# The last chunk's outputs made by quarters of 16 steps, three of them within its own steps

### What does this kernel compute?

```python
xn = layernorm(x)
h = layernorm(xn) * ln_g + ln_b
h = h + conv3(h)                                  # depthwise over time
gate, input_gate = split(h @ gate_w.T + gate_b)
b = h * sigmoid(input_gate) @ B_w.T + B_b
c = h @ C_w.T + C_b
for t in range(2048):                             # state of 64 numbers per row
    s = layernorm(s @ A_bar + b[t]) * st_g + st_b
    ys[t] = c[t] * s
ssm = (ys @ D_w.T + D_b) * sigmoid(gate)
out = x + ssm * silu(xn @ W.T + xn @ V_r @ C.T + b_ffn)
```

### What does the change do?

The last chunk's part C is made in four quarters of 16 steps. Quarters 0, 1 and 2 stand at new places in iteration 31's own steps, quarter 3 follows the last step. The gate matmuls of iteration 31 move from places 30 to 45 to places 25 to 40. For the last chunk x is loaded by quarters into `xa`, sums go to `z`, and each quarter is stored by one transfer in place of eight for the chunk.

```diff
--- before.py
+++ after.py
@@ -75,8 +75,15 @@
 V_G = (49, 50, 53, 54, 57, 58, 61, 62)
 POOL_LN = range(33, 46)
 
-PE_GATE_LAST = range(30, 46)
-V_G_LAST = (37, 38, 41, 42, 49, 50, 53, 54)
+PE_GATE_LAST = range(25, 41)
+V_G_LAST = (30, 31, 34, 37, 38, 41, 42, 45)
+LAST = NC - 1
+PE_W_LAST = (42, 43, 53)
+PE_SSM_LAST = (48, 50, 57)
+PE_O_LAST = (52, 54, 61)
+V_YS_LAST = (46, 49, 56)
+V_SG_LAST = (50, 51, 52, 53, 59, 60)
+V_ADD_LAST = (54, 55, 57, 58, 62, 63)
 
 
 PE_HALO = (0, 0, 1, 1)
@@ -170,7 +177,8 @@
             stats_done mv_done mean_done var_done ln_done z_done zfill y_done halo_y t1_done conv_half xnorm_done xn_done xfill xnT_done
             ig_mm igs_done xg_done b_mm dT_done dfill dtok_done c_mm cT_done
             ffn_mm silu_done gate_mm gates_done g_done
-            wr_done wrfill sn_done ys_done ssm_mm sg_done ofill o_done""".split() + OUT + D_IN + W_IN
+            wr_done wrfill sn_done ys_done ssm_mm sg_done ofill o_done
+            last_x last_wr last_wT last_sn last_ys last_ssm last_sg last_o last_add last_out""".split() + OUT + D_IN + W_IN
         s = {n: sem(n) for n in names}
 
         vcol = {n: i for i, n in enumerate(VEC)}
@@ -239,6 +247,19 @@
                     return
 
 
+        def quarter(a, q):
+
+            return a.rearrange("p (b q t) -> p q b t", b=B, q=NQ)[:, q]
+
+        def of_rows(a):
+
+            return a.rearrange("p (b t) -> p b t", b=B)
+
+        last_p = LAST % 2
+        last_w = [banks[5 + q % 2] for q in range(NQ)]
+        last_ssm = [banks[4 + 3 * (q % 2)] for q in range(NQ)]
+        last_o = [banks[1 + q % 2] for q in range(NQ)]
+
         block = ctx.enter_context(nc.Block())
 
         @block.sync
@@ -302,6 +323,19 @@
                     sp.dma_start(out[BJ * j + h, bass.ds(c * CT, CT), :],
                                  o[CT * h:CT * h + CT, j, :]).then_inc(s[OUT[j]], 16)
 
+            def load_last_x():
+                wait_for(sp, "xn_done", NJ, LAST, NJ)
+                hold(sp)
+                for q in range(NQ):
+                    sp.dma_start(xa[:, q, :], x[:, CT * LAST + QT * q:CT * LAST + QT * (q + 1), :]
+                                 ).then_inc(s["last_x"], 16)
+
+            def send_last(q):
+                wait_for(sp, "last_add", 2, q, 2)
+                hold(sp)
+                sp.dma_start(out[:, CT * LAST + QT * q:CT * LAST + QT * (q + 1), :], z[:, q, :]
+                             ).then_inc(s["last_out"], 16)
+
             prefetch_xa(1)
 
             for q in range(NQ - 1):
@@ -315,6 +349,8 @@
                     send_d(i, NQ - 1)
                 if "A" in parts and (middle or i + 2 < NC):
                     prefetch_xa(i + 2)
+                if i == LAST:
+                    load_last_x()
                 if "F" in parts:
                     send_w(i, 0)
                     send_w(i, 1)
@@ -333,9 +369,14 @@
                 iteration(i, "ASFC", True)
             iteration(NC - 2, "AFC", False)
             iteration(NC - 1, "FC", False)
-            iteration(NC, "C", False)
+            send_last(0)
+            send_last(1)
+            send_w(LAST, NQ - 1)
+            send_last(2)
+            send_last(3)
             for name in OUT:
-                sp.wait_ge(s[name], 16 * BJ * NC)
+                sp.wait_ge(s[name], 16 * BJ * LAST)
+            sp.wait_ge(s["last_out"], 16 * NQ)
 
 
         @block.gpsimd
@@ -408,7 +449,6 @@
                 iteration(i, "ASFC")
             iteration(NC - 2, "AFC")
             iteration(NC - 1, "FC")
-            iteration(NC, "C")
 
 
         @block.scalar
@@ -626,7 +666,15 @@
                 iteration(i, i % 2, "ASFC")
             iteration(NC - 2, 0, "AFC")
             iteration(NC - 1, 1, "FC")
-            iteration(NC, 0, "C")
+            for q in range(NQ):
+                if q == 0:
+                    wait_for(act, "wrfill", 1, LAST, 0)
+                wait_for(act, W_IN[q], 16, LAST, 16)
+                a_(wr[:, q, 0:S], wtok[:, q, CD:CD + S], ACT.Copy,
+                   scale=wtok[:, q, CR:CR + 1]).then_inc(s["last_wr"], 1)
+                wait_for(act, "last_wT", 1, q, 1)
+                bank = last_w[q][0:S, 0:P]
+                a_(bank, bank, ACT.Identity, bias=sm("st_b"), scale=sm("st_g")).then_inc(s["last_sn"], 1)
 
 
         @block.vector
@@ -753,6 +801,35 @@
                 ins = V.tensor_tensor(o[:, j, part], tbank["o", j][:, part], xc[:, j, part], ALU.add)
                 if h:
                     ins.then_inc(s["o_done"], 1)
+
+            def last_states(q):
+                wait_for(dve, "last_sn", 1, q, 1)
+                if q == 0:
+                    wait_for(dve, "cT_done", 1, LAST, 1)
+                    wait_for(dve, "ssm_mm", KH, LAST, 0)
+                V.tensor_tensor(of_rows(ys[0:S, P * q:P * (q + 1)]), of_rows(last_w[q][0:S, 0:P]),
+                                quarter(cT[last_p][:], q), ALU.mult).then_inc(s["last_ys"], 1)
+
+            def last_gated(q, h):
+                if h == 0:
+                    wait_for(dve, "last_ssm", 1, q, 1)
+                    if q == 0:
+                        wait_for(dve, "g_done", KH, LAST, KH)
+                        wait_for(dve, "b_mm", 1, LAST, 1)
+                for m in range(2 * h, 2 * h + 2):
+                    ins = V.tensor_tensor(of_rows(xg[:, m, P * q:P * (q + 1)]),
+                                          of_rows(last_ssm[q][:, P * m:P * (m + 1)]),
+                                          quarter(G[last_p][:, m, :], q), ALU.mult)
+                ins.then_inc(s["last_sg"], 1)
+
+            def last_sum(q, h):
+                if h == 0:
+                    wait_for(dve, "last_o", 1, q, 1)
+                    if q == 0:
+                        dve.wait_ge(s["last_x"], 16 * NQ)
+                        wait_for(dve, "xfill", KH, LAST, KH)
+                part = slice(HH * h, HH * (h + 1))
+                V.tensor_tensor(z[:, q, part], last_o[q][:, part], xa[:, q, part], ALU.add).then_inc(s["last_add"], 1)
 
             def square_sum(i, t):
                 wait_for(dve, "w_ready", CT, i, t + 1)
@@ -914,6 +991,13 @@
                             gated_ssm(i - 1, *divmod(V_SG.index(t), 2), 1 - p)
                         if t in V_ADD:
                             add_x(i - 1, *divmod(V_ADD.index(t), 2))
+                    if i == LAST:
+                        if t in V_YS_LAST:
+                            last_states(V_YS_LAST.index(t))
+                        if t in V_SG_LAST:
+                            last_gated(*divmod(V_SG_LAST.index(t), 2))
+                        if t in V_ADD_LAST:
+                            last_sum(*divmod(V_ADD_LAST.index(t), 2))
 
             iteration(0, 0, "ASF")
             iteration(1, 1, "ASFC")
@@ -921,7 +1005,11 @@
                 iteration(i, i % 2, "ASFC")
             iteration(NC - 2, 0, "AFC")
             iteration(NC - 1, 1, "FC")
-            iteration(NC, 0, "C")
+            last_states(3)
+            for h in range(2):
+                last_gated(3, h)
+            for h in range(2):
+                last_sum(3, h)
 
 
         @block.tensor
@@ -1021,6 +1109,37 @@
                 wait_bank(pe, M_USERS, "ssm", m, i, middle)
                 mm(mbank["ssm", m][:], DT[:, P * m:P * m + P], ys[:],
                    start=True, stop=True).then_inc(s["ssm_mm"], 1)
+
+            def last_fill_w(q):
+                wait_for(pe, "last_wr", 1, q, 1)
+                if q == 0:
+                    wait_for(pe, "xg_done", KH, LAST, KH)
+                    wait_for(pe, "sg_done", KH, LAST, 0)
+                if q >= 2:
+                    wait_for(pe, "last_ys", 1, q - 2, 1)
+                tp(last_w[q][:, 0:P], wr[:, q, :], ident[:]).then_inc(s["last_wT"], 1)
+
+            def last_mm(q):
+                wait_for(pe, "last_ys", 1, q, 1)
+                if q < 2:
+                    wait_for(pe, "sg_done", KH, LAST, 0)
+                    wait_for(pe, "g_done", KH, LAST, KH)
+                else:
+                    wait_for(pe, "last_sg", 2, q - 2, 2)
+                for m in range(KH):
+                    ins = mm(last_ssm[q][:, P * m:P * (m + 1)], DT[:, P * m:P * (m + 1)], ys[:, P * q:P * (q + 1)],
+                             start=True, stop=True)
+                ins.then_inc(s["last_ssm"], 1)
+
+            def last_fill_o(q):
+                wait_for(pe, "last_sg", 2, q, 2)
+                if q < 2:
+                    wait_for(pe, "o_done", NJ, LAST, 0)
+                else:
+                    wait_for(pe, "last_add", 2, q - 2, 2)
+                for m in range(KH):
+                    ins = tp(last_o[q][:, P * m:P * (m + 1)], xg[:, m, P * q:P * (q + 1)], ident[:])
+                ins.then_inc(s["last_o"], 1)
 
             def look_ahead(i, u):
 
@@ -1123,6 +1242,13 @@
                     if F and t in gate_at:
                         m, k = divmod(gate_at.index(t), KH)
                         gate(i, m, k, p, i, middle)
+                    if i == LAST:
```

(10 more changed lines are left out.)

### What does the profiler show before the change?

How to read it: one execution, slowest core, us unless ns; L and a number is a source line. 1 busy time by engine, 2 the same in 40 slices (tenths; PEclk the granted TensorE clock), 3 DMA queues, 4 the chain that set the end, 5 groups by cost and what they waited for, 6 DMA issues and landing times.

```text
span 2548.5 us, 42474 instructions
## 1 busy us (share of the span) xinstructions
PE 2472.2 (97%) x10001; PEld 1303.5 (51%) x10001; DVE 2199.2 (86%) x10937; ACT 1006.3 (39%) x1834; POOL 1270.9 (50%) x2480
## 2 busy tenths in 40 slices
PE   6899999999999999999999999999999999999986
PEld 3445555555555555555555555555555555555543
DVE  4688898888899888898888899888899888899876
ACT  3343344434344434334444334444344444334310
POOL 1355554455555455555455555455555455555442
PEclk8899999999999999999999999999999999999997
DMA  3111121221121221121222121122111122112112
GB/s 109 24 42 42 40 53 47 54 59 42 40 55 49 51 59 42 40 57 47 51 58 49 40 50 50 47 58 57 38 44 51 49 56 59 41 40 54 31 37 52
DMA packets 99798, 125.19 MB, mean 49 GB/s; under 512 B 32159, under 2 KB 48735, under 8 KB 99552
## 3 DMA queue, kind: packets, MB, share of 16 engines
q1 hardware_dynamic: 98912, 121.43, 19.5%
q10 hardware_dynamic: 640, 1.05, 0.1%
HBM read 71.96 MB, written 33.55 MB: 41 GB/s over the span
## 4 chain that ended last, share of the span: by engine, by line
POOL 48%; DVE 33%; issue 13%; PE 3%; ACT 0%; POOLq 0%; DVEq 0%; DMA 0%; ACTq 0%; SPq 0%
POOL dw L352 43%; DVE wq L760 14%; DVE dw L771 9%; DVE dw L785 9%; POOL ln L374 5%; PE bank L996 1%; PE bank L936 0%; ACT z L422 0%; PE bank L1029 0%; POOLq L223 0%; PE bank L987 0%; POOL ln L376 0%; PE bank L1061 0%; POOL ln L378 0%; POOL ln L377 0%
## 5 line engine op out<-in xcount | busy, mean ns | idle before, releaser
L352 POOL TENSOR_TENSOR dw<-q,minus_half 8x1 f32<-8x1 f32 x2048 | 1101.7, 538 | 1185.7 <-DVE wq L760 1154.9
L1029 PEld LDWEIGHTS bank<-Mscan,wT 128*65 128x65 f32 x2046 | 218.3, 136 | 660.2 <-issue 652.9
L987 PE MATMUL bank<-xnorm,gateT 128*128 128x512 f32 x1024 | 508.2, 595 | 0.0
L760 DVE SCALAR_TENSOR_TENSOR wq<-dw 8x65 f32<-8x65 f32 x2048 | 443.7, 217 | 70.3
L996 PE MATMUL bank<-xnorm,gateT 128*128 128x512 f32 x1024 | 502.7, 598 | 1.1 <-issue 1.1
L979 PE MATMUL bank<-xnT,WT 128*128 128x512 f32 x1024 | 495.7, 595 | 0.0
L1029 PE MATMUL bank<-Mscan,wT 128*65 128x128 f32 x2046 | 408.3, 281 | 33.3 <-DVE wT L788 24.9
L1030 PE MATMUL bank<-Mscan,wT 128*65 128x128 f32 x2046 | 393.3, 274 | 0.0
L785 DVE SCALAR_TENSOR_TENSOR dw<-dw 8x64 f32<-8x64 f32 x1024 | 280.1, 273 | 121.3 <-POOL dw L352 90.6
L771 DVE SCALAR_TENSOR_TENSOR dw<-dw 8x64 f32<-8x64 f32 x1024 | 281.1, 275 | 89.9 <-POOL dw L352 82.7
L775 DVE SCALAR_TENSOR_TENSOR dw<-bank,dw 8x128 f32<-8x128 f32 x1024 | 342.7, 335 | 8.9 <-PE bank L1030 8.0
(11 more groups left out here) (140 smaller groups left out, 2745.9 us busy)
## 6 DMA issues: line engine op xcount, KB each, us to landing
xc<-in_x SPq DMA_DIRECT2D x264, 128.0 KB, 2.7
out<-o SPq DMA_DIRECT2D x256, 128.0 KB, 2.4
xa<-in_x SPq DMA_DIRECT2D x248, 128.0 KB, 2.7
dw<-dtok SPq DMA_DIRECT2D x128, 96.0 KB
wtok<-dw SPq DMA_DIRECT2D x128, 33.0 KB
gateT<-in_gateT SPq DMA_DIRECT2D x1, 2048.0 KB
xa<-in_x ACTq DMA_DIRECT2D x8, 128.0 KB, 3.7
WT<-in_WT SPq DMA_DIRECT2D x1, 1024.0 KB, 6.0
```

What stands on the lines that cost most here:

```text
L352: nc.gpsimd.tensor_tensor(dw[0:B, t, CR:CR + 1], q[:], minus_half[0:B, 0:1], ALU.pow).then_inc(s["r_ready"], 1)
L760: V.scalar_tensor_tensor(out=wq[:], in0=w_eps, scalar=1.0 / S, in1=w_eps, op0=ALU.mult, op1=ALU.mult, accum_out=q[:]).then_inc(s["q_ready" ...
L987: ins = mm(mbank["gate", m][:], gateT[:, k, P * m:P * m + P], xnorm[p][:, k, :], start=(k == 0), stop=(k == KH - 1))
L1029: mm(scanP[0:WIDE, 0:2 * S], wT[:, 0:WIDE], Mscan[:, 0, :], start=True, stop=False)
```

### What were the times without the change?

| | |
|---|---|
| time, median of 3 runs | 2551.97 us (2548.98 to 2552.64) |
| the profiled execution's own time | 2550.3 us |
| its span in the profile | 2548.5 us |
| PE busy | 2472.2 us (97%) |
| DVE busy | 2199.2 us (86%) |
| POOL busy | 1270.9 us (50%) |
| ACT busy | 1006.3 us (39%) |
| chain that ended last | POOL 48%, DVE 33%, issue 13%, PE 3% |

### What was predicted before the run?

Bounds: behind chunk 31's last step, work with no overlap; in the steps, the chain from step to step. 2551.97 - 8 (tail) + 2.5 (steps) gave 2546.5 us, between 2543 and 2550.

### Faster or slower?

About level: a run takes 0.33% less time than it did.

The changed kernel takes 2543.33 us (median of 9 runs, 2540.63 to 2544.71); the kernel before, run beside it, 2551.96 us (9 runs, 2548.98 to 2553.90). The ratio is 0.9967, 95% interval 0.9957 to 0.9977: 8.4 us less, 5.9 to 11.0. The forecast was 2546.5 us, from 2543 to 2550.

What follows compares the result with a forecast made beforehand.

Steps and rivals of the forecast that it cites:

- the tail: Behind chunk 31's last step, where nothing overlaps: a quarter of the work stays there, together some 8 us less.
- Transpose, matmuls: Behind the last step, with 128 columns: transposes' start to matmuls' start 1.6 us less, matmuls 3.5 us less.
- products and sums: Behind the last step, matmuls' end to first sum: four products and four transposes in a row, 2.2 us, 0.7 more.
- The stretch from the first sum to the end: End of the kernel: two sums, one issue and a landing, about 4.3 us instead of 8.1, 3.8 less.
- what comes back in the steps: Last chunk's scan steps: three quarters of the work moved there lengthen them, 2.5 us likeliest, 0.5 to 5 possible.
- VectorE's added work lengthens eight steps: Last chunk's steps: one more VectorE instruction at eight even places, 0.16 us per pair, some 1.5 us.
- a cost of 0.3 us: Last chunk's steps: gate matmuls end five places sooner, so the low clock may begin sooner, 0.3 us.
- nearly all vanishes: Last chunk's steps: if the added matmuls hold the clock up, nearly all of the time coming back vanishes.
- 0.6 us beyond the slack: Last chunk's steps: a quarter's matmuls, some 2 us, overrun the 1.3 us free in a pair by 0.6, three times.

### Why was the prediction right in direction and wrong about the steps?

**Main cause: the work behind the last step is a quarter of what it was.** From the last states' store to the end the kernel took 21.03 us before and 13.94 after: 7.09 less. With the quarters alone, the gate matmuls left at places 30 to 45, the tail was 13.9 us and the kernel took 2546.76 us against 2552.23, ratio 0.9978 (0.9969 to 0.9987). The prediction took 8 us for the tail (the stretch behind the last step) and had the reason: nothing overlaps there.

**In the tail one piece was mis-sized.** Transpose, matmuls (2.0 forecast, 2.08 measured), products and sums came within 0.2 us. The stretch from the first sum to the end was put at 4.3 us and took 5.35. Its two sums took some 0.85 us until the store's issue, which leaves 3.45 us of the forecast for the one 256 KB store; from its issue to the end it took 4.5 us, against 2.9 for the last of the eight 128 KB stores before.

**The step that failed: what comes back in the steps.** The prediction had the 64 scan steps of the last chunk lengthen by 2.5 us, because work added at TensorE's half clock (1.2 GHz) overruns the slack of a pair of steps and VectorE's added work lengthens eight steps. Its pieces add up to 3.6 us, with eight times 0.16 us put at 1.5 and not 1.3; 2.5 us was a choice below that, for the case that the clock stays up. The steps became 2.48 us shorter, 78.74 to 76.26 us. One thing shortened them, and another kept the added work from lengthening them.

- What shortened them: the gate's shift, which the prediction read only as a cost of 0.3 us (the low clock begins sooner behind the gate). In the kernel before the gate matmuls began behind a pause in which TensorE had only look-aheads, the small matmuls that every two steps need. The first half of a look-ahead went from 0.41 to 0.66 us, that is from 2.4 to 1.2 GHz, two gate matmuls took 1.9 us each instead of 1.02, and step 33, waiting for the look-ahead behind them, took 3.35 us instead of 1.18. These rows stood in the trace of before. With the gate's shift alone step 33 took 1.19 us and the steps 76.47 us. With the gate left in place and five unused matmuls put in the pause, step 33 also took 1.18 us, so it is the clock and not the place.
- What kept them short: the added work found the clock mostly up, 0.99 over the last 16 us of steps. It had been 0.50 there, and with the gate's shift alone it was 0.50, too. From the start of step 45 to that of step 63 the kernel took 21.83 us before and 21.78 after, so on balance the added work cost nothing there. The prediction named this case (nearly all vanishes) but not as the likeliest, and one execution doesn't show how often it holds: with the quarters alone the clock fell to 0.50 again over the last 8 us of steps.

The prices at the half clock held in part. Quarter 0's matmuls met it in the changed kernel, too (1.92 us), and were put at 0.6 us beyond the slack; the look-ahead behind them began only 0.05 us later than usual. Quarter 2's work met it in the kernel with the quarters alone: steps 59, 61 and 63 took 1.58, 1.43 and 1.56 us instead of the 1.22 or 1.23 of the kernel before at the same clock, 0.9 us in all, where the forecast's pieces have about 1.1 for a quarter. The steps as a whole took 79.85 us there, 1.1 more than before. Part of that lies at steps 45, 47 and 48 (1.43, 1.40 and 1.45 us): ahead of 47 and 48 this kernel alone has gate products, and ahead of 45 the states' transposes stand with gate matmuls in front of the look-ahead.

So the sum -8 + 2.5 should have read about -7 - 2.5 for the profiled execution. The measured -8.4 us lies between, near the lower bound of the range. That it lies within is partly luck: 8 us less and the prediction's own 0.5 to 5 us in the steps give 2544.5 to 2549 us, and the time was 2543.33.

The Trainium skill, page "TensorE: Matmul & The Clock Gate", section "HAM oscillation — how this bites in real kernels", describes matmuls that, behind a wait, begin again at the low clock. The trace agrees: 1.92 us for a gate matmul behind the pause, 1.02 us where the pause was filled. Here the pause was not one long wait: TensorE was idle for at most 1.74 us at a time, with look-aheads between.

**What stays open.** The traces are of one execution each. The gate's shift saves 2.1 us of its profiled execution, but over 11 runs its ratio is 0.9997 (0.9989 to 1.0006), 2.8 us less to 1.5 more. Of 27 executions of the kernel before, the six shortest (2546.88 to 2549.77 us) had a mean granted clock of 0.990 to 0.992 and the others 0.984 to 0.987, so the half clock doesn't take the same share of each; whether step 33 meets it in every one is not known. Next to the quarters the shift does show in the times: 2546.76 us with the quarters alone (11 runs, 2541.00 to 2548.49), 2543.33 with both (9 runs, 2540.63 to 2544.71), 3.4 us apart where the last iterations in the two profiles are 3.5 us apart. But these runs overlap, and they were taken in two sets (kernel before 2552.23 and 2551.96 us). How the measured 8.4 us divide over many executions is thus settled only for the greater part, the tail.

### What carries over to other kernels?

Work that is left alone behind the last step of a serial chain costs its full length; cut it by pieces into the chain's own idle places, and price what remains by its last transfer, too. When matmuls are moved, look at what TensorE did just before their old and new place: a group that begins behind a thin stretch can run at half clock and delay everything queued behind it. Here starting it sooner, or even filling the gap with useless matmuls, took that delay away in the traces, though the median times did not resolve the gain. A price read at the half clock holds only if the added work doesn't itself lift the clock.

### What did the runs show of the hardware?

- More work on TensorE made the scan faster: with five matmuls that nothing reads the last chunk's steps took 76.35 us instead of 78.74, in one profiled execution each.
- TensorE's granted clock fell from 1.00 to 0.50 without a long wait: ahead of the fall stood look-aheads of some 0.6 us each, with at most 1.74 us idle between them.
- When the clock rises behind the last step differs between kernels with the same tail: the tail's matmuls took 5.55 us in the kernel before, 5.73 with the gate's shift alone and 6.71 with the filled pause. Why is not shown.
- One store of 256 KB took 4.5 us from issue to the end of the span, with its DMA engines under half busy (0.22 to 0.45); of eight stores of 128 KB queued one behind the other the last took 2.9 us.
